# Two mixture-of-experts layers: routing and expert products in one stage, with a region of rows for each expert

**Trace summary.** How to read it: one execution, slowest core, us unless ns; L and a number is a source line. 1 busy time by engine, 2 the same in 40 slices (tenths; PEclk the granted TensorE clock), 3 DMA queues, 4 the chain that set the end, 5 groups by cost and what they waited for, 6 DMA issues and landing times. The chain is left out here.

```text
span 3603.6 us, 70800 instructions
## 1 busy us (share of the span) xinstructions
PE 3226.5 (90%) x25849; PEld 2115.9 (59%) x25849; DVE 2447.5 (68%) x3704; ACT 2022.0 (56%) x3991; POOL 1094.4 (30%) x1139
## 2 busy tenths in 40 slices
PE   4999969995999967875699999999999999999897
PEld 3899969994889856764233333333334333333786
DVE  6343456646343449883688888888788888883599
ACT  2355522222355534542177777777687777777564
POOL 1666543311756666532010101010101111010254
PEclk8999989996999979987599999999899999999998
DMA  5355420000255521014010101000000101000000
GB/s 204 117 173 176 152 61 28 25 4 13 94 176 173 174 86 33 15 69 152 20 32 3 31 6 28 11 24 15 16 24 12 28 8 31 2 2 5 24 18 30
DMA packets 122444, 206.71 MB, mean 57 GB/s; under 512 B 18544, under 2 KB 75888, under 8 KB 122096
## 3 DMA queue, kind: packets, MB, share of 16 engines
q1 hardware_dynamic: 109808, 168.53, 14.3%
q0 software_dynamic: 12288, 33.57, 2.9%
HBM read 127.58 MB, written 73.92 MB: 56 GB/s over the span
## 5 line engine op out<-in xcount | busy, mean ns | idle before, releaser
L2095 DVE TENSOR_REDUCE soft4h_top<-soft4h_ap 128x2 f32<-128x1024 f32 (+3 forms) x1152 | 1257.7, 1133 | 269.6 <-PE soft4h_ap L1916 180.8
L2053 ACT ACTIVATE soft4h_p<-soft4h_st 128x512 f32<-128x512 f32 (+3 forms) x2304 | 1175.3, 560 | 358.0 <-PE soft4h_st L1978 303.7
L1978 PE MATMUL soft4h_st<-soft4h_qs,soft4h_ks 50*128 50x512 f32 (+3 forms) x2304 | 787.6, 444 | 3.3 <-issue 3.3
L1916 PE MATMUL soft4h_ap<-soft4h_ks,soft4h_qs 48*128 48x512 f32 (+3 forms) x2304 | 711.7, 446 | 71.2 <-DMA soft4h_ks<-soft_qk_parts 41.6
L2002 PE MATMUL soft4h_op<-soft4h_p,soft4h_vh 128*17 128x256 f32 (+1 forms) x8704 | 713.9, 382 | 8.7 <-ACT soft4h_op_sb L2063 8.1
L1978 PEld LDWEIGHTS soft4h_st<-soft4h_qs,soft4h_ks 50*128 50x128 f32 x2304 | 338.0, 186 | 491.5 <-ACT soft4h_p L2053 392.3
L547 DVE TENSOR_TENSOR experts_h<-experts_h 128x512 fp32r<-128x512 f32 x248 | 211.7, 867 | 398.3 <-ACT experts_h L521 398.3
L1916 PEld LDWEIGHTS soft4h_ap<-soft4h_ks,soft4h_qs 48*128 48x128 f32 x2304 | 313.3, 190 | 143.6 <-DVE soft4h_top L2095 90.1
L468 PE MATMUL experts_yp<-moe_first,experts_h 128*128 128x256 f32 x1984 | 364.5, 282 | 0.0
L2002 PEld LDWEIGHTS soft4h_op<-soft4h_p,soft4h_vh 128*17 128x17 f32 x8704 | 151.5, 95 | 315.3 <-ACT soft4h_p L2053 152.2
L468 PEld LDWEIGHTS experts_yp<-moe_first,experts_h 128*128 128x128 f32 x1984 | 308.7, 188 | 0.7
(11 more groups left out here) (248 smaller groups left out, 5004.7 us busy)
## 6 DMA issues: line engine op xcount, KB each, us to landing
moe_raw<-in_up SPq DMA_DIRECT2D x48, 512.0 KB, 3.4
moe_raw<-in_dn SPq DMA_DIRECT2D x48, 512.0 KB, 6.1
experts_xr<-slots_x SPq DMA_DIRECT2D x46, 512.0 KB, 4.4
slots_y<-moe_xn SPq DMA_DIRECT2D x46, 512.0 KB
soft_qk_parts<-soft4p_parts SPq DMA_DIRECT2D x32, 512.0 KB, 2.9
soft4h_qs<-soft_qk_parts SPq DMA_DIRECT2D x384, 32.0 KB
slots_x<-route_blank SPq DMA_DIRECT2D x23, 512.0 KB, 14.9
soft4h_ks<-soft_qk_parts SPq DMA_DIRECT2D x128, 64.0 KB
```

Of the source, the lines that this page charges most:

```text
L1916: return pe.matmul(ap[slot][:, h, 0:width], qs[k][b:b + KA, t * P:(t + 1) * P], ks[k][b:b + KA, c * N:c * N + width], start=True, stop=c ! ...
L1978: pe.matmul(bank[h][:, lo:N], ks[k][b:b + KS, kt * P:(kt + 1) * P], qs[k][b:b + KS, g * N + lo:(g + 1) * N], start=True, stop=True).then_i ...
L2053: act.activation(p[i % P_RING][:, h, lo:N], st[(2 * i + h) % ST_RING][:, lo:N], ACT.Exp, scale=SCALE).then_inc(m["exp_done"], 1)
L2095: dve.reduce_max(top[g % 2][:, :, t % TG, c:c + 1], ap[slot][:, :, 0:width], AX_X).then_inc(m["a_free"], 1)
```

**Starting point.**

| what | value |
|---|---|
| median of 3 runs | 3605.1 us |
| the profiled execution, its span | 3605.64 us, 3603.6 us |
| mean granted TensorE clock | 0.942 |
| PE busy | 3226.5 us (90%) |
| DVE busy | 2447.5 us (68%) |
| ACT busy | 2022.0 us (56%) |
| POOL busy | 1094.4 us (30%) |
| L429, scatter, POOL, x128 | 127.0 us, mean 992 ns |
| waits of POOL L434 (split of an expert's first weight) for PE L461 | 94.9 us in 44 waits |
| waits of POOL L439 (split of its second weight) for PE L468 | 109.3 us in 44 waits |
| PE and DVE busy from 100 to 120 us | 20.00 and 7.22 us |
| first PE instruction of the last shared group, first layer | 160.72 us |

**Reference program.**

```
# x: 4096 tokens of 256 values; D = 256, F = 512, E = 8 experts, 1 shared expert
def _L0_ffn_ref(x, router_w, router_b, w_up, w_down, shared_w_up, shared_w_down):
    logits = xt @ router_w.T + router_b
    probs = softmax(logits)
    top_vals, top_idx = top_k(probs, 2)
    top_vals = top_vals / sum(top_vals)
    combine = sum(one_hot(top_idx, E) * top_vals[..., None], axis=1)
    h = einsum('td,efd->tef', xt, w_up)
    y = einsum('tef,edf->ted', silu(h), w_down)
    out = einsum('ted,te->td', y, combine)
    hs = einsum('td,sfd->tsf', xt, shared_w_up)
    return out + einsum('tsf,sdf->td', silu(hs), shared_w_down)

x = x + 0.5 * _L0_ffn_ref(layernorm(x), ...)      # layer 1: moe
x = x + _L0_attn_ref(layernorm(x), ...)           # linear attention
x = x + 0.5 * _L0_ffn_ref(layernorm(x), ...)      # layer 3: moe
x = x + 0.5 * _L1_ffn_ref(layernorm(x), ...)      # square of relu, 5 spiking steps
x = x + _L1_attn_ref(layernorm(x), ...)           # softmax attention
x = x + 0.5 * _L1_ffn_ref(layernorm(x), ...)
```

**Patch.** The two stages of an expert layer become one (stage_moe). Each expert has a region of 4608 rows of its own in slots_x, so the place of a row is known when the tiles before it have been counted (before_me), without the totals of all tiles. x is loaded and its statistics are taken in five pieces of 4, 4, 8, 8 and 8 tiles; the reciprocal root is taken on GpSimd by a power. The shared expert's products go in 32 positions, four to a group; the transposes, the logits, the choice and the places of a group are worked out at chosen positions between them, and each group is scattered when its places are known. Rows behind the filled part of each region are blanked by a store at a register's row. A table says for each of the 23 blocks its expert and its first row in slots_x, and the rows are loaded from a register's row. The places in slots_y are still packed by blocks and are worked out, with the shares, at the start of the experts' blocks. The x1 and x2 of the stage are rings of 16 tiles. The shared expert's first product uses two banks in turn. The diff, cut to its core; lines that were taken away are those of the kernel above:

```diff
+REGION = 4096 + BLOCK
+TAIL = BLOCKS - 4096 * 2 // BLOCK
+ROWS = 8 * REGION + TAIL * BLOCK
...
+def load_x(sp, core, x_dram, pieces, x_in, const_dram, const_in, lo, hi):
     xv = x_dram.rearrange("(t p) d -> p t d", p=P)
+    for n in range(lo, hi):
+        a, b = pieces[n]
+        sp.dma_start(core["x"][:, a:b, :], xv[:, a:b, :]).then_inc(x_in[n], 16)
+        if n == 0:
             for name in CONSTANTS:
                 sp.dma_start(core[name][:, :], const_dram[name]).then_inc(const_in, 16)
...
+def stage_moe(nc, core, stage, x1, x2, xn, route, router, first_up, first_dn, up_dram, dn_dram, NE, load=None):
...
+    XG = 4
+    POS = G * FT
+    PARTS = ((0, 4), (4, 8), (8, 16), (16, 24), (24, 32))
+    slots_x, slots_y, slot, share = route["slots_x"], route["slots_y"], route["slot"], route["share"]
+    def tiles_at(pos):
+        g, f = pos // FT, pos % FT
+        if g < 2:
+            return range(TT + 8 * g + 2 * f, TT + 8 * g + 2 * f + 2)
+        t = TT + 16 + TT * (g - 2) + f
+        return range(t, t + 1) if t < T else range(0)
+    def group_at(half):
+        if 0 <= half < 4:
+            return half
+        return 4 + (half - 4) // 2 if half >= 4 and half % 2 == 0 and half < 2 * G - 4 else None
+    events = [half for half in range(2 * G) if group_at(half - 1) is not None or group_at(half - 2) is not None]
...
+        lgTp = hp[2][0:E, :]
+        lgp = hp[3][:, 0:TT * E].rearrange("p (t e) -> p t e", e=E)
+        rank = hp[3][:, TT * E:2 * TT * E].rearrange("p (t e) -> p t e", e=E)
+        total = hp[3][:, 2 * TT * E:2 * TT * E + E]
...
+        def columns(t):
+            return slice(t % (XG * TT) * P, (t % (XG * TT) + 1) * P)
+        def group_columns(g):
+            return slice(g % XG * N, (g % XG + 1) * N)
...
         @block.sync
         def _(sp):
+            if load:
+                load_x(sp, core, load[0], PARTS, x_in, load[1], const_in, 0, 2)
+            sp.dma_start(raw_up[:, :], up_first).then_inc(weights_in[0], 16)
+            sp.dma_start(rw[:, :, :], router["w"]).then_inc(rw_in, 16)
+            sp.dma_start(rb[:, :], router["b"]).then_inc(rw_in, 16)
+            sp.dma_start(before[:, :], router["before"]).then_inc(before_in, 16)
+            if load:
+                load_x(sp, core, load[0], PARTS, x_in, load[1], const_in, 2, 3)
+            sp.dma_start(raw_dn[:, :], dn_first).then_inc(weights_in[1], 16)
+            if load:
+                load_x(sp, core, load[0], PARTS, x_in, load[1], const_in, 3, 5)
+                sp.wait_ge(cleared, 5)
+                for j in range(TAIL):
+                    at = E * REGION + j * N
+                    sp.dma_start(slots_x[at:at + N, :].rearrange("(p r) d -> p (r d)", p=P), blank[:, :]).then_inc(tail_blanked, 16)
+            sp.wait_ge(cleared, 5)
+            sp.wait_ge(table_done, 1)
+            for e in range(E):
+                row = sp.value_load(blank_at[0:1, e:e + 1], min_val=0, max_val=E * REGION - N)
+                sp.dma_start(slots_x[bass.ds(row, N), :].rearrange("(p r) d -> p (r d)", p=P), blank[:, :]).then_inc(blanked, 16)
+            sp.wait_ge(table_done, 2)
+            sp.wait_ge(blanked, 16 * E)
+            if load:
+                sp.wait_ge(tail_blanked, 16 * TAIL)
             sp.wait_ge(scattered, 16 * 2 * T)
             def store(j):
@@ -402,31 +197,63 @@
                 sp.dma_start(out, y_out[j % 2]).then_inc(stored[j % 2], 16)
             for j in range(BLOCKS):
+                row = sp.value_load(table[0:1, 1, j:j + 1], min_val=0, max_val=ROWS - N)
                 if j >= 2:
                     sp.wait_ge(tr_done, j - 1)
+                src = slots_x[bass.ds(row, N), :].rearrange("(t p) d -> p t d", p=P)
                 sp.dma_start(xr[j % 2][:, :, :], src).then_inc(xr_in[j % 2], 16)
+                e = sp.value_load(table[0:1, 0, j:j + 1], min_val=0, max_val=NE - 2)
                 if j:
                     sp.wait_ge(up_split, j)
+                else:
+                    sp.wait_ge(first_split, 2)
                 sp.dma_start(raw_up[:, :], up_dram[bass.ds(e, 1), :, :].rearrange("e p n -> (e p) n")).then_inc(up_in, 16)
                 if j >= 2:
                     store(j - 2)
+                e = sp.value_load(table[0:1, 0, j:j + 1], min_val=0, max_val=NE - 2)
                 if j:
                     sp.wait_ge(dn_split, j)
                 sp.dma_start(raw_dn[:, :], dn_dram[bass.ds(e, 1), :, :].rearrange("e p n -> (e p) n")).then_inc(dn_in, 16)
             store(BLOCKS - 2)
             store(BLOCKS - 1)
+            for k in range(2):
+                sp.wait_ge(stored[k], 16 * ((BLOCKS + 1 - k) // 2))
         @block.gpsimd
         def _(pool):
+            pool.memset(half_neg[:, :], -0.5).then_inc(half_set, 1)
+            for k in range(2):
+                pool.memset(ends[k][:, 0:E], 0.0).then_inc(cleared, 1)
+            pool.memset(ones[:, :], 1.0).then_inc(cleared, 1)
+            pool.memset(before_me[:, 0, :], 0.0).then_inc(cleared, 1)
+            pool.memset(blank[:, :], 0.0).then_inc(cleared, 1)
+            pool.wait_ge(half_set, 1)
+            def part_rstd(q):
+                lo, hi = PARTS[q]
+                pool.wait_ge(var_done, q + 1)
+                pool.tensor_tensor(ln["rstd"][:, lo:hi], var[:, lo:hi], half_neg[:, 0:hi - lo], ALU.pow).then_inc(rstd_done, 1)
+            def split(n):
+                w_raw, _, part1, part2 = (first_up, first_dn)[n]
+                pool.wait_ge(weights_in[n], 16)
+                pool.tensor_copy(part1[:, :], w_raw[:, :]).then_inc(first_cast, 1)
+                pool.wait_ge(first_cast, n + 1)
+                pool.tensor_tensor(part2[:, :], w_raw[:, :], part1[:, :].bitcast(F32), ALU.subtract).then_inc(first_split, 1)
+            part_rstd(0)
+            split(0)
+            part_rstd(1)
+            part_rstd(2)
+            split(1)
+            part_rstd(3)
+            part_rstd(4)
+            for g in range(G):
+                pool.wait_ge(slot_done, g + 1)
+                for t in range(g * TT, (g + 1) * TT):
+                    for k in range(2):
+                        at = bass.IndirectOffsetOnAxis(ap=slot_x[:, k, t:t + 1], axis=0)
+                        pool.indirect_dma_start(slots_x[:, :], at, xn[:, t, :], None).then_inc(scattered, 16)
...
         @block.tensor
         def _(pe):
+            def x_transposes(t):
+                pe.wait_ge(xn_ready, t + 1)
+                if t > 1:
+                    pe.wait_ge(x2_done, t - 1)
+                for c in range(DC):
+                    mm = pe.transpose(turned_tile(t)[:, c, :], xn[:, t, c * P:(c + 1) * P], core["ident"][:, :])
+                mm.then_inc(turned, 1)
+            def shared_up(n):
+                g, f = n // FT, n % FT
+                if f == 0:
+                    pe.wait_ge(x2_done, (g + 1) * TT)
+                if n == 0:
+                    pe.wait_ge(first_split, 1)
+                if n > 1:
+                    pe.wait_ge(act_done, n - 1)
+                at, k = group_columns(g), 0
+                for w, v in ((up1, x1), (up1, x2), (up2, x1)):
+                    for c in range(DC):
+                        mm = pe.matmul(hp[n % 2][:, :], w[:, c * F + f * P:c * F + (f + 1) * P], v[:, c, at],
+                                       start=(k == 0), stop=(k == 5))
+                        k += 1
+                mm.then_inc(hp_ready, 1)
+            def shared_down(n):
+                g, f = n // FT, n % FT
+                if n == 0:
+                    pe.wait_ge(first_split, 2)
+                if f == 0 and g:
+                    pe.wait_ge(y_taken, g * 2)
+                pe.wait_ge(h_split, n + 1)
+                for t in range(TT):
+                    for k, (a, b) in enumerate(((h1, dn1), (h1, dn2), (h2, dn1))):
+                        mm = pe.matmul(yp[t // 2][:, t % 2, :], a[:, f, t * P:(t + 1) * P], b[:, f * D:(f + 1) * D],
+                                       start=(f == 0 and k == 0 and t % 2 == 0), stop=(f == FT - 1 and k == 2),
+                                       skip_group_check=True)
+                    if f == FT - 1 and t % 2:
+                        mm.then_inc(yp_ready, 1)
+            def logits(g):
+                pe.wait_ge(x2_done, (g + 1) * TT)
+                pe.wait_ge(rw_split, 2)
+                if g:
+                    pe.wait_ge(lgT_done, g)
+                k = 0
+                for w, v in ((rw1, x1), (rw1, x2), (rw2, x1)):
+                    for c in range(DC):
+                        mm = pe.matmul(lgTp, w[:, c, :], v[:, c, group_columns(g)], start=(k == 0), stop=(k == 5))
+                        k += 1
+                mm.then_inc(router_done, 1)
+            def routing(half):
+                ranked, seen = group_at(half - 2), group_at(half - 1)
+                if half in events:
+                    if events.index(half):
+                        pe.wait_ge(misc_read, events.index(half))
+                    if ranked is not None:
```

(257 more changed lines are left out.)

409 lines of the change are left out of this document (92 added, 317 removed).

**Outcome.** Change in run time: +0.62%.

The kernel takes 3632.4 us (3630.29 to 3633.21, 4 runs) where the kernel before took 3606.0 us beside it: a ratio of 1.0062, with a 95% interval from 1.0048 to 1.0075. It is 26 us slower. The profiled execution spans 3630.3 us against 3603.6.

The account below looks back on a forecast made before the run. TensorE was taken to bound the kernel from the first shared product on; gains of 36 and 27 us in the two expert layers plus one for barrier and half-clock start gave 3605 - 64 = 3541 us, between 3522 and 3562.

Parts of the forecast that it names:

- the removal: Start of both expert layers: shared products no longer wait for routing, beginning at 14 instead of 79.54 us, second layer 849.
- 4 us of stalls: Merged stage, first third: VectorE's small operations come faster than TensorE's slack absorbs, so 4 us were added, giving 122.
- the sum: Merged stage: 92 us shared products plus 26 routing on TensorE is 118, plus 4 of waiting is 122 us.
- that term: Merged stage: VectorE's 44 us of routing, cut into eight groups, costs perhaps 20 us more in small operations.
- the end of the scatters: Merged stage: 64 scatters at about 1.27 us, 81 us, begin near 38 us and end before the shared products do.
- TensorE's own routing work: Between the shared products: measured 33 us busy, part at half clock and with gaps counted in, so about 26 at pace.
- The starts: First shared product: at 14 us in the first expert layer, at 849 us in the second.
- The named way to slower: 46 expert blocks: register-addressed loads arrive late, 1.6 us a block, 74 us, kernel about 3615 us; slower had chance 0.04.
- 36 us that were forecast as a gain: First expert layer: shared products end at 14 + 122 = 136 us instead of 172, a gain of 36.
- forecast gain of 27: Second expert layer: shared products end at 849 + 122 = 971 us instead of 998, a gain of 27.

**Why the prediction was wrong.**

The prediction said 3541 us, a gain of 64; the kernel came out 26 us slower than before. It had the removal right: the routing that ran alone in front of the shared products, 79.5 us in the first expert layer and some 66 in the second, shrank to 16.0 and 12.5 us. The steps that failed are those for what comes back.

- **The main cause: the merged order makes TensorE wait in three places.** On GpSimd, on VectorE and in the routing of the last groups, something that TensorE needs next stands behind something that it doesn't need. The prediction allowed 4 us of stalls in the phase in which the shared expert's products run, and left the gap between that phase and the first expert's block out of the sum; measured were 20 us of stalls and a gap of 13.7 us instead of 2.9 in the first layer, and 20 and 13.2 us in the second. With those three places reordered, and nothing else changed, the kernel took 3575.0 us, which turns a loss of 26 us into a gain of 32.
- **GpSimd:** the split of the shared expert's down weight was queued behind the reciprocal root of the third piece of statistics, which waits for VectorE. TensorE stood still for 8.7 us and then ran at half clock (1.2 of 2.4 GHz): in the second layer the granted clock was 0.50 for the 6 us behind that wait. With that split alone moved ahead of the root, the kernel took 3616.6 us. It gained 14 us for two waits of 8.7, as waits for VectorE's transposed tiles grew from 1.8 to 4.4 us in each layer.
- **VectorE:** it added a group's shared result only after a whole routing event, and the next group's down products need the bank that this frees: 9.4 us in seven waits. With the addition alone moved into the event the kernel took 3610.0 us. The prediction looked at VectorE's total (92.5 us busy of 147.9, so there is room) and not at what stands ahead of the operation that TensorE waits for. It added 20 us to VectorE's work for the smaller pieces; up to the end of the shared products VectorE was busy for 89.0 us before and 101.3 after, so that term was rather too high, and the stalls came all the same. The Trainium skill's page "PSUM — Partial Sum Buffer", under "Engine vs sequencer instructions", says that the queues of ScalarE, VectorE and GpSimd are strictly first in, first out; the trace agrees, as a reordering of one call took this wait from 9.4 to 1.3 us.
- **The gap that the sum lacked:** the prediction compared the end of the scatters with the end of the shared products, and said that they end before it. They did, but by some 2.5 us only. They were to start near 38 us and take 81 without a break; they started at 62.31, behind the reciprocal roots of the last two pieces in GpSimd's queue, and later waited 6.9 and 8.1 us for the places of the last two groups:

```profile
150.25 0.95 POOL L256 DMA_INDIRECT slots_x<-moes_xn,moe_slot_x  x1 [8.14 <-DVE moe_slot_x L546]
...
160.40 0.96 POOL L256 DMA_INDIRECT slots_x<-moes_xn,moe_slot_x  x1 [0.30 <-issue]
```

  Behind the last scatter follow the end of the eight stores of blank rows, issued from 151.38 to 162.8 us, then the load of the first block's rows (issued at 167.73), and the load and split of its weights, which ended at 177.6. In the kernel before, the last scatter ended at 163.0 us, and the loads of rows and weights were issued well ahead of the last shared product at 171.9:

```profile
162.08 0.96 POOL L429 DMA_INDIRECT slots_x<-moe_xn,core_slot  x1 [0.30 <-issue]
...
166.25 0.38 SPq L409 DMA_DIRECT2D experts_xr<-slots_x  x1
...
166.84 0.36 SPq L412 DMA_DIRECT2D moe_raw<-in_up  x1
```

  With the last four groups of tiles alone routed earlier, the gap fell to 2.9 us and the kernel took 3600.8 us. By the medians that is the largest effect of the three, though its interval overlaps that of the earlier addition.
- **TensorE's own routing work was mis-sized.** The sum put 26 us a layer for it, below the 33 us that the trace of before showed (a busy time, in which no gaps are counted); in the first layer it took 127.9 - 92.7 = 35.3 us, in the second, at a granted clock of 0.92 over the phase against 0.95, 131.1 - 92.5 = 38.7, and 124.7 - 92.7 = 32.0 us in the first layer of the kernel with the three reorderings, where the clock was 0.99. So the row of before was right, and the discount on it was the mistake.
- **The starts** were put at 14 us and, in the second layer, 849. They came at 16.0 and 858.8; of the latter 6.0 us is the later start of the stage. Just ahead of the start TensorE waited 3.9 and 5.4 us for VectorE, which takes the statistics of the second piece before it finishes the first tiles; no run changed that order.
- **The named way to slower was not it.** Row loads at a register's address were to cost 1.6 us in each of 46 blocks. Two layers' blocks took 562.3 us where they had taken 556.4. Of the 5.9 us, 4.5 lie in the two first blocks, which start behind the gap at a clock of 0.60 and 0.62. Each further block took 12.12 us before, and 12.19 in the first layer and 12.12 in the second after, so such loads cost 0.07 us a block at most. The three reorderings kept them.

The first layer's account: 16.0 (start) + 92.7 (shared products) + 35.3 (routing work) + 20.0 (stalls) + 13.7 (gap) = 177.7 us to the first expert product, against 79.5 + 92.7 + 2.9 = 175.1 before. Against the 36 us that were forecast as a gain stand 2.0 + 0.7 + 9.3 + 16.0 + 10.8 = 38.8 us by which start, shared products, routing work, stalls and gap were put too low: the layer came out 2.6 us later. In the second layer the same terms are 3.7 + 0.5 + 12.7 + 16.2 + 10.3 = 43.4 us against a forecast gain of 27, and it lost 16.0. So stalls and gap are over half of what was missed. In the kernel with the three reorderings the first layer's stalls are 5.6 us and its gap 4.6; what still parts its 3575 us from the forecast 3541 is mostly the routing work and the start.

Of the 26.7 us between the two profiled executions, 18.6 arise ahead of the two layers' first expert products and 5.9 in the experts' blocks. The other 2.2 us lie in stages whose code is the same: 387 us between the two layers before and 386 after, and 2324 us from the last expert copy to the end before and 2327 after. Over the six kernels here the first of these took 385 to 390 us and the second 2324 to 2330, so the 2.2 us are within what the same code varies by.

What stays open: no run changed the work that stands ahead of the start, so what a different order there would give back is not shown.

**What to carry to other kernels.**

When a stage that ran alone is folded into a stage that keeps TensorE busy, list for every engine and for the DMA-issuing queue what stands ahead of each thing that TensorE will wait for; an engine with over a third of its time free still stalls another one through its order. Follow the chain behind the stage too: the last place of the last group decides when the next stage's loads can start, and a chain that was hidden by 9 us before (last scatter done at 163.0, last shared product at 172.2) needs to be hidden after. Sum from the rows as they stand; a discount on a measured busy time needs a row of its own.

**What the runs showed of the hardware.**

A wait costs more than its length, since TensorE's clock is halved behind it: after 8.7 us of idling the down products with 256 columns started 0.21 us apart, and 0.12 us apart soon after.

```profile
31.82 0.41 PE L305 MATMUL moe_yp<-moes_second,moe_h 128*128 128x256 f32 x1
32.03 0.63 PE L305 MATMUL moe_yp<-moes_first,moe_h 128*128 128x256 f32 x2
...
38.71 0.28 PE L305 MATMUL moe_yp<-moes_first,moe_h 128*128 128x256 f32 x1
38.83 0.28 PE L305 MATMUL moe_yp<-moes_second,moe_h 128*128 128x256 f32 x1
```

In the second layer, the windows with that wait, right behind it, and behind both (the column after POOL's is the granted clock; 0.50 is 1.2 of 2.4 GHz):

```profile
858.00:878.00 20.00, 10.51 (x39) 8.87 (x40) 11.85 (x30) 5.63 (x11) 4.96 (x3) 0.67 0.00 1
874.00:880.00 6.00, 5.69 (x21) 5.23 (x22) 2.50 (x6) 0.77 (x2) 0.26 (x1) 0.50 0.01 3
878.00:898.00 20.00, 19.73 (x118) 15.74 (x117) 16.39 (x62) 8.69 (x21) 1.64 (x1) 0.95 0.00 0
```

The Trainium skill's page "TensorE: Matmul & The Clock Gate", under "Part 1: The HAM clock gate (the "warmup" mystery)", says that the clock of TensorE follows how busy it has been of late, with 1.2 GHz after idling; the trace agrees, with 0.50 in the 6 us behind the wait and 0.95 in the window from 878 us.

VectorE's work can be slowed by what GpSimd does beside it. While GpSimd split the down weight (27.93 to 31.4 us), VectorE's normalisation of two tiles took 3.52 us, and 0.72 us later on:

```profile
28.02 3.52 DVE L54 TENSOR_SCALAR moes_xn<-core_x,moe_ln_mean,moe_ln_rstd 128x256 f32<-128x256 f32 x2 [1.08 <-POOL moe_ln_rstd L235]
...
36.02 0.72 DVE L54 TENSOR_SCALAR moes_xn<-core_x,moe_ln_mean,moe_ln_rstd 128x256 f32<-128x256 f32 x2
```

With the split moved earlier, those two tiles took 0.73 us, and four tiles beside which the split then ran took 3.28 us, where they had taken 1.38.

GpSimd's power on a 128x8 tile took 1.64 us, and on 128x4 1.01 us, so 8 values a partition cost it more than a cast of 128x1024 at 1.04 us.
